# Second projection: the score row is copied out of the accumulator and the row maxima are spread over three tiles; in the tail of the edge counts the root comes later and VectorE copies the last row

## The edit

In the counts' tail the root moves behind ScalarE's fourth copy, and VectorE makes the tenth copy after its reciprocal. In the second projection ScalarE first copies the score row out of bank 5 into `sources_row`, from which the maxima read; tile 1's matrix work, which writes bank 5, waits for that copy. The first four maxima release `high(1)`; the fifth stands ahead of `low(1)`, the next four ahead of `low(2)`, the tenth behind it. `UNDER` is 4.

```diff
...
                                         act.wait_ge(s_used, t + 1)
                                         nc.scalar.activation(hot_dst[:, g * GT + q, :], far_dst[:, g * GT + q, :], ACT.Relu,
                                                              bias=ones[:, 0:1], scale=-1.0).then_inc(s_hotd, 1)
-                        act.wait_ge(s_deg, 1)
-                        nc.scalar.activation(deg[:, :], deg[:, :], ACT.Sqrt).then_inc(s_sqrt, 1)
-                        for k in range(NT):
+                        for k in range(NT - 1):
                             act.wait_ge(s_cT, k + 1)
                             nc.scalar.copy(CT[:, k, :], banks(3 * (k % 2), NP)).then_inc(s_cTe, 1)
+                            if k == 3:
+                                act.wait_ge(s_deg, 1)
+                                nc.scalar.activation(deg[:, :], deg[:, :], ACT.Sqrt).then_inc(s_sqrt, 1)
 
                     @block.vector
                     def _(dve):
...
                             v.tensor_scalar(mask[:, j, 0:NODES], C[:, j, 0:NODES], 0.0, NEGATIVE, ALU.is_equal, ALU.mult)
                         dve.wait_ge(s_sqrt, 2)
                         v.reciprocal(dinv[:, :], deg[:, :])
+                        dve.wait_ge(s_cT, NT)
+                        v.tensor_copy(CT[:, NT - 1, :], banks(3 * ((NT - 1) % 2), NP))
 
                     @block.tensor
                     def _(pe):
...
             staged = sb("staged", [P, 2 * HID])
             h1hi = [over(f"h1hi{u}", home, 0, [P, KH, P]) for u, home in enumerate(("staged", "region_p"))]
             h1lo = [over(f"h1lo{u}", home, HID, [P, KH, P]) for u, home in enumerate(("staged", "region_p"))]
-            unused2 = region_h[:, REST:REST + NP]
+            sources_row = region_h[:, REST:REST + NP]
+            unused2 = region_h[:, REST + NP:REST + 2 * NP]
             uvT2 = region_h[:2, REST + NP:REST + 2 * NP]
+            UNDER = -(-4 * HID // NP)
             hot_place = region_h[:, REST:REST + RQ * NP // 2].bitcast(bf16).rearrange(
                 "p (q j s) -> p q j s", q=RQ, s=P)
             rows2 = region_p[:2 * NT, UPPER + KH * DIM:UPPER + KH * DIM + P]
...
                         nc.scalar.copy(w2hi[:, k, :], banks(2 * (k % 2), DIM)).then_inc(s_w2h, 1)
                     high(0)
                     act.wait_ge(s_uv2t, 1)
+                    nc.scalar.copy(sources_row, banks(5, NP)).then_inc(s_uv2, 1)
                     nc.scalar.copy(uv2[:, :, :], PS[:, 4, 2 * P:2 * P + 2 * NT].rearrange("p (j c) -> p c j", c=2)).then_inc(s_uv2, 1)
                     high(1)
                     for j in range(NT):
...
                     v.tensor_copy(next_rel[:, :], first[:, :]).then_inc(s_runs, 1)
 
                     def maximum(j):
-                        link(v.tensor_tensor_reduce(out=unused2[:, 0:NODES], in0=mask[:, j, 0:NODES], in1=banks(5, NODES), scale=1.0,
+                        link(v.tensor_tensor_reduce(out=unused2[:, 0:NODES], in0=mask[:, j, 0:NODES], in1=sources_row[:, 0:NODES], scale=1.0,
                                                     scalar=NEGATIVE, op0=ALU.add, op1=ALU.max, accum_out=M2[:, j:j + 1]))
 
                     for k in range(KH):
...
                                         ALU.subtract).then_inc(s_h1l, 1)
 
                     low(0)
-                    dve.wait_ge(s_uv2t, 1)
-                    for j in range(NT):
+                    dve.wait_ge(s_uv2, 1)
+                    for j in range(UNDER):
                         maximum(j)
-                    dve.wait_ge(s_uv2, 1)
+                    dve.sem_inc(s_M2, 1)
+                    maximum(UNDER)
+                    low(1)
+                    for j in range(UNDER + 1, NT - 1):
+                        maximum(j)
+                    low(2)
+                    maximum(NT - 1)
+                    dve.wait_ge(s_uv2, 2)
                     v.tensor_scalar(u2p[:, :], uv2[:, 0, :], 1.0 - NEG_SLOPE, None, ALU.mult)
                     v.tensor_scalar(u2n[:, :], uv2[:, 0, :], NEG_SLOPE, None, ALU.mult)
                     link(v.scalar_tensor_tensor(M2[:, :], M2[:, :], NEGATIVE / 2, M2[:, :], ALU.is_gt, ALU.mult))
...
                             ins.then_inc(s_srct, 1)
                             dve.wait_ge(s_srct, r + 1)
 
-                    low(1)
                     one_hots(0)
                     for j in range(1, NT):
-                        if j + 1 < NT:
+                        if 2 < j + 1 < NT:
                             low(j + 1)
                         sources(j - 1)
                         one_hots(j)
...
 
                     for j in range(NT):
                         pe.wait_ge(s_h1l, j + 1)
+                        if j == 1:
+                            pe.wait_ge(s_uv2, 1)
                         if j >= 2:
                             pe.wait_ge(s_p2t, j - 1)
                         for k in range(KH):
...
                                                             stop=(k == KH - 1 and n == 2))
                         last.then_inc(s_p2d, 1)
                         if j == 1:
-                            pe.wait_ge(s_M2, 1)
+                            pe.wait_ge(s_M2, 2)
                             nc.tensor.transpose(banks(7, P)[:2 * NT, :], shifted2[:, :, :].rearrange("p c j -> p (c j)"),
                                                 ident[:, :]).then_inc(s_turned, 1)
                         if j:
```

## The program it belongs to

```python
h = h @ W2.T                                   # 1250 x 1024 times 1024 x 768
a_src = einsum('nhc,hc->nh', h, att_src2)      # one score per node as a source
a_dst = einsum('nhc,hc->nh', h, att_dst2)      # one score per node as a target
e = leaky_relu(a_src[src] + a_dst[dst])
m = segment_max(e, dst)                        # largest logit of each target
ex = exp(e - m[dst])
...
deg = segment_sum(ones, dst2) + 1.0            # of the relational layer's edges
dinv = rsqrt(deg)
```

## The kernel as it stood

| | |
|---|---|
| time, median of 3 executions | 2399.26 us (2398.96 to 2400.1) |
| the profiled execution's own time | 2401.71 us |
| its span, first to last instruction | 2399.9 us |
| mean granted TensorE clock | 0.972 |
| TensorE busy | 2233.2 us, 93% of the span |
| VectorE busy | 1427.7 us, 59% |
| ScalarE busy | 701.2 us, 29% |
| ScalarE's root of the degrees | 0.21 us, at 305.43 us |
| ScalarE's ten copies into CT, mean of one | 1.226 us |

### Its profile

The page is one execution under the profiler, slowest core; times in us unless marked ns, Lnnn a source line. Parts: engine busy times, 40 slices in busy tenths (PEclk is TensorE's granted clock), DMA queues, the critical chain, the costliest instruction groups (busy, mean ns, idle before and its releaser), DMA issues. The chain is left out here.

```text
span 2399.9 us, 45673 instructions
## 1 busy us (share of the span) xinstructions
PE 2233.2 (93%) x14259; PEld 1811.1 (75%) x14304; DVE 1427.7 (59%) x2090; ACT 701.2 (29%) x1000; POOL 693.6 (29%) x677
## 2 busy tenths in 40 slices
PE   6989999488888989999999999999999997999999
PEld 4666654488856777788888888888888884555788
DVE  8789979999967877534444444444444432343331
ACT  4257621255531135322222222222222210000121
POOL 0000000000017477234444444442111115777100
PEclk9999999799998999999999999999999998999999
DMA  5000011111024542435666555556555547889114
GB/s 174 1 2 0 0 47 45 67 45 45 23 56 179 200 181 75 156 119 185 198 214 211 190 197 184 200 201 220 192 197 184 196 152 288 302 273 310 64 43 121
DMA packets 134239, 343.93 MB, mean 143 GB/s; under 512 B 26487, under 2 KB 51618, under 8 KB 134040
## 3 DMA queue, kind: packets, MB, share of 16 engines
q1 hardware_dynamic: 77754, 164.21, 19.9%
q0 software_dynamic: 36512, 123.96, 15.9%
q10 hardware_dynamic: 19902, 54.81, 5.9%
HBM read 253.35 MB, written 89.56 MB: 143 GB/s over the span
## 5 line engine op out<-in xcount | busy, mean ns | idle before, releaser
L1736 PE MATMUL PS<-wparts,own 128*128 x2448 | 445.1, 340 | 0.0
L1736 PE MATMUL PS<-wparts,shared 128*128 x2448 | 441.7, 338 | 0.0
L182 POOL DMA_INDIRECT slot_of<-slot_table,slot_at x176 | 190.3, 1081 | 785.0 <-DMA slot_table<-region_x 702.0
L1736 PEld LDWEIGHTS PS<-wparts,own 128*128 128x128 f32 x2448 | 375.8, 188 | 49.6
L1736 PEld LDWEIGHTS PS<-wparts,shared 128*128 128x128 f32 x2448 | 373.8, 188 | 48.0
L1624 DVE COPY CT<-PS 128x768 f32<-128x768 f32 x136 | 129.9, 955 | 235.5 <-PE PS L1736 230.9
L1900 PE MATMUL PS<-mg,hotd 128*128 128x512 f32 x704 | 231.3, 492 | 10.5 <-DMA mg<-msg_dram,slot_of 6.6
L975 PE MATMUL PS<-region_h,region_x 128*128 128x129 f32 x1600 | 197.4, 284 | 30.8 <-DVE region_x L931 30.6
L975 PEld LDWEIGHTS PS<-region_h,region_x 128*128 128x128 f32 x1600 | 189.2, 197 | 38.7 <-issue 22.0
L1425 POOL DMA_INDIRECT edges<-h_dram,rtab x69 | 88.0, 1276 | 446.6 <-PE PS L1703 439.8
L1900 PEld LDWEIGHTS PS<-mg,hotd 128*128 128x128 f32 x704 | 135.3, 193 | 106.2 <-issue 90.2
(11 more groups left out here) (350 smaller groups left out, 3294.7 us busy)
## 6 DMA issues: line engine op xcount, KB each, us to landing
region_h<-in_L_gnn_W_rel_dram SPq DMA_DIRECT2D x34, 2304.0 KB, 12.8
msg_dram<-CT ACTq DMA_DIRECT2D x136, 384.0 KB, 2.4
msg_dram<-CT SPq DMA_DIRECT2D x54, 384.0 KB
region_p<-m_rows SPq DMA_DIRECT2D x16, 640.0 KB, 5.0
ct_dram<-CT SPq DMA_DIRECT2D x1, 6400.0 KB, 29.0
region_h<-ct_dram SPq DMA_DIRECT2D x10, 640.0 KB, 4.8
region_p<-in_L_gnn_W_dram SPq DMA_DIRECT2D x2, 3072.0 KB, 12.4
region_h<-uv_rows SPq DMA_DIRECT2D x8, 640.0 KB, 3.8
```

Source lines behind the costliest of these rows:

```text
L182: pool.indirect_dma_start(result[:, t:t + 1], None, table, bass.IndirectOffsetOnAxis(index[:, t:t + 1], 0)).then_inc(done[c % 2], 16)
L1736: last = nc.tensor.matmul(banks(PRODUCT[u], DIM)[:, a:a + w], g[u][:, k, :], w_[:, a:a + w], start=(k == 0 and n == 0), stop=(k == KD - 1 ...
```

## On the chip

The edit hardly moved the run time (-0.20%).

| | before | changed |
|---|---|---|
| median of 16 executions each | 2400.27 us | 2395.39 us |
| lowest and highest | 2397.91, 2402.58 us | 2392.86, 2398.95 us |
| ratio, 95% interval | | 0.9980 (0.9973 to 0.9987) |
| span of the profiled execution | 2399.9 us | 2395.3 us |
| its own time | 2401.71 us | 2397.09 us |

The kernel is 4.9 us faster, 0.20%. In the profile's rows the bracket at the end is the engine's idle time before the work and what ended it; "issue" there means that the profile shows nothing that it waited for. The two stretches of the profiled executions say where. The counts' tail, from the first transpose to the first matmul of the next stage, took 19.25 us (300.89 to 320.14) and takes 14.80 us (300.84 to 315.64).

The account below looks back on a forecast made before the run. The prediction took ScalarE's copies to pace the counts' tail and VectorE the second projection behind tile 1. It summed 2399.3 - 2.2 - 1.0 to about 2396.0 us, range 2393.2 to 2398.7 in 8 of 10 cases.

Parts of the forecast that it names:

- each stretch passes its gain to the end through a barrier: Counts' tail and second projection: each changed stretch ends in a barrier, so what it gains should pass to the end.
- The tail gains 2.2 us: Counts' tail: the end moves from 319.83 to about 317 to 318, 1.7 to 2.9 us less, say 2.2.
- it put the first copy at 302.9: Counts' tail: without the root in front, ScalarE's first copy starts about 302.9, when TensorE has turned one group.
- Nine copies of 1.30 us behind 302.9: Counts' tail: ScalarE's copies at 1.30 us each bring the ninth to an end near 315.5, or 316.7 with a reload.
- the forecast's 317: Counts' tail: VectorE's copy of the tenth row ends near 317 to 318.
- A reload of ScalarE's functions of about 1.2 us: Counts' tail: the root may cost a function reload amid the copies, about 1.2 us, ending the ninth near 316.7.
- VectorE's copy of the last row, about 1.5 us,: Counts' tail: VectorE copies the tenth row in about 1.5 us, ending near 317 to 318.
- TensorE's 8.49 us wait in the projection would only move: Second projection: most of TensorE's 8.49 us wait for tile 1 moves behind tile 1, from 742 to 751.
- The projection gains 1.0 us, 0.5 to 1.7: Second projection: VectorE sets the pace afterwards, so it gains 0.5 to 1.7 us, say 1.0, not 8.5.
- The forecast sum: Whole kernel: 2.2 us from the tail and 1.0 from the projection, taken off 2399.3 us.
- faster by over 0.2%: Whole kernel: outcome more than 0.2% faster than before, chance 0.16.
- within 0.2%: Whole kernel: outcome within 0.2% of the kernel before, chance 0.80.

## Afterwards

### Why the time came out below the forecast, inside its range

The main cause of the 4.9 us is the place of the root. It had stood in front of ScalarE's first copy out of the accumulator, and waited for VectorE's degrees, so the first copy started 4.66 us after the first transpose; behind the fourth copy it lets the first start after 1.35 us. That is 3.3 us. With the tail's change alone the kernel's median was 3.5 us below the kernel before, and with the root alone put back in front, the tail took 20.34 us and the kernel was 3.05 us slower than the changed one.

The rest of the tail's 4.5 us (19.25 to 14.80), 1.1 us, goes with TensorE's clock behind the wait for the first copy, and was not set apart from it by an experiment. With the root in front and the first transposes at full clock, TensorE stood 3.42 us for the first copy, and its granted clock was 0.50 over the 3.2 us that followed. In the kernel before it stood 1.97 us, and the clock over the next stretch was 0.67, with ScalarE waiting 0.70 and 0.91 us for slower transposes ahead of its third and fourth copies. In the changed kernel, without the wait, it stayed at 1.00, and twenty transposes took 2.44 us; in the one execution of the new tail that began at 0.50, it was at 1.00 from 305.2 to 310.0 us. Those stretches of the kernel before and of the changed one, in that order (columns: stretch, length, busy time and count of TensorE, its weight loads, VectorE, ScalarE, GpSimd, TensorE's granted clock, DMA share, GB/s):

```profile
306.80:312.00 5.20, 5.17 (x31) 4.93 (x31) 5.20 (x9) 3.54 (x3) 0.00 (x0) 0.67 0.03 6
```

```profile
303.40:308.70 5.30, 4.89 (x40) 4.31 (x40) 5.27 (x8) 4.86 (x7) 0.00 (x0) 1.00 0.22 36
```

Point by point:

- *That each stretch passes its gain to the end through a barrier* held: the next stage's first matmul comes 4.50 us earlier in the profiled execution (320.14 to 315.64), and the second projection's first matmul, 371 us on, still 4.59 us earlier (691.27 to 686.68).
- *The tail gains 2.2 us* is the term that was mis-sized: it measured 4.5 us in the profiled executions. Three steps of it failed. First, it put the first copy at 302.9, with the transposes at the speed that the trace of before showed, 3.95 us for twenty. In the changed kernel's trace, and in four of the five experiments, twenty took 2.40 us, and the first copy started at 302.19: 0.7 us. Second, the chain was added up wrong. Nine copies of 1.30 us behind 302.9 end at 314.6, and not near 315.5: 0.9 us. The rate itself was right: in the changed kernel the nine took 11.75 us, 1.31 each, and ended at 313.94. Third, the 2.2 was the middle between a tail with a reload of ScalarE's functions and one without, which holds about 0.6 us for a reload that never came. One execution of the new tail did start slowly, thirty transposes in 4.97 us; its tail took 16.21 us and VectorE's copy ended at 316.92. That this lies close to the forecast's 317 is luck: its first copy started at 303.40, 0.5 us later than forecast, and the slip in the chain made up for it.
- *A reload of ScalarE's functions of about 1.2 us* did not come: the root took 0.21 us, the next copy started 0.17 us behind it, and the pairs of copies kept their 2.63 us. The Trainium skill, "ScalarE activation tables: per-element evaluation and per-set limits", section "What a function is on this engine", says that two functions in different sets are one table load of 1283 ns apart, and two in one set need none. The traces agree: such a load is a row of its own there, 1.28 us long. In the kernel before one stands ahead of the square root of an earlier stage and the next only ahead of an exponential, with none at the root of the degrees between them; in the changed kernel they stand at 50.44 and 445.49 us. So the trace of before already showed that the root needs no reload:

```profile
49.60 1.28 ACT L401 ACT_TABLE_LOAD   x1
...
450.10 1.28 ACT L865 ACT_TABLE_LOAD   x1 [0.49 <-DVE region_x L923]
```

- *VectorE's copy of the last row, about 1.5 us,* took 1.49 us. It gains nothing: with ScalarE making all ten copies the tail took 14.53 us, 0.27 us less. TensorE turns the last row just as ScalarE ends its ninth copy, and ScalarE's own copy would take 1.2 us.
- *That TensorE's 8.49 us wait in the projection would only move* held, in place and size: 1.19 and 6.84 us behind tile 1, because VectorE makes the first tables after the same maxima. With five of the ten maxima left out the wait was 2.81 us and the stage 5.55 us shorter, so it is VectorE's work that sets it.
- *The projection gains 1.0 us, 0.5 to 1.7* was right in kind and somewhat high: the four kernels with the new order took 152.25 to 152.51 us, the two with the old 152.69 and 153.11, so 0.2 to 0.9 us. With the projection's change alone the kernel's ratio to before was 0.9996 (0.9987 to 1.0005), no difference that can be told. The first reduce did come 1.35 us earlier (63.30 to 61.95 us after the first matmul). What the forecast did not have is that some of the lead is given back near the end: against the kernel with the tail alone changed, it was 1.48 us at the seventh group's reduce and 0.54 us at the eighth's, as the next fences show.

The changed kernel, two rows of its timeline and two stretches (columns: stretch, length, busy time and count of TensorE, its weight loads, VectorE, ScalarE, GpSimd, TensorE's granted clock, DMA share, GB/s):

```profile
816.32 1.17 PE L1268 MATMUL PS<-region_p,region_h 128*128 128x20 bf16 x40 [1.47 <-DVE region_p L1199]
...
828.76 1.11 DVE L1207 TENSOR_REDUCE rtab<-PS 128x20 f32 x4 [1.40 <-PE PS L1268]
```

```profile
815.00:820.00 5.00, 3.68 (x49) 3.29 (x50) 4.07 (x8) 1.63 (x2) 0.00 (x0) 0.79 0.00 0
820.00:825.00 5.00, 5.00 (x27) 4.34 (x26) 5.00 (x5) 0.00 (x0) 0.00 (x0) 0.87 0.01 3
```

The same place where the tail alone is changed and the projection keeps its old order:

```profile
817.82 1.17 PE L1259 MATMUL PS<-region_p,region_h 128*128 128x20 bf16 x40 [0.59 <-DVE region_p L1189]
...
829.32 1.11 DVE L1197 TENSOR_REDUCE rtab<-PS 128x20 f32 x4 [0.47 <-PE PS L1259]
```

```profile
815.00:820.00 5.00, 4.41 (x60) 3.70 (x59) 4.24 (x7) 1.75 (x2) 0.00 (x0) 1.00 0.00 0
820.00:825.00 5.00, 5.00 (x31) 4.40 (x30) 4.83 (x6) 0.00 (x0) 0.00 (x0) 1.00 0.01 3
```

In the new order TensorE waits 1.47 us for the tables there, its clock is granted at 0.79 and 0.87 over the two stretches, and VectorE, which had waited 0.47 us for the tile that follows, waits 1.40: 0.93 us given back. The four kernels with the new order and all ten maxima wait 1.40 to 1.43 us there, the two with the old order 0.47. That the longer wait is what brings the clock down is not shown: the changed kernel had waited 1.47 us one group earlier too, ahead of 805.07, and its clock stayed at 1.00 from 805 to 815.

The forecast sum was 3.2 us against 4.9 measured: by the profiled executions the tail was worth 2.3 us more, and the projection some tenths less. By the medians the tail's change alone gave 3.5 us and the projection's alone 1.3, each with an interval of about 2 us to either side. The time, 2395.39 us, lies only 0.6 us below the forecast, and part of that is luck: the forecast started from 2399.3 us for the kernel before, whose median over more executions was 2400.27. The time sits on the edge between "faster by over 0.2%" (given 0.16) and "within 0.2%" (given 0.80): the ratio's interval reaches to both sides.

### What to carry to other kernels

A small instruction that waits for another engine costs more in front of a queue than its own length: here 0.21 us of work held ten copies and, through the accumulator, TensorE with its clock. When a wait on TensorE is to go, look whether the matmuls behind it run at a lower clock, and count that too, and before adding up, look whether the rates in the one trace at hand are those of its usual start. Add a chain of copies up again before its end goes into a sum: here the slip was 0.9 us, a fifth of the tail's gain. When one engine's wait is removed, ask which engine made it and whether its work still stands ahead of the next thing that is waited for; if so the wait comes back one step later.

### What the runs showed of the hardware

- The same transposes, behind the same work, ran at two speeds in different executions: twenty in 2.40 us in five traces at a granted clock of 1.00, and twenty in 3.95 us and thirty in 4.97 us in the other two, where it was 0.50 from 300.8 to 303.2 us. In all seven TensorE had stood 2.19 us ahead of the one matmul before them, so the length of that wait does not decide. With the new tail the slow start went with a tail 1.41 us longer (16.21 against 14.80).
- After a wait of 3.42 us TensorE was granted 0.50 of its clock, the 1.2 GHz level, in both kernels that had that wait. The Trainium skill, "TensorE: Matmul & The Clock Gate", Part 1, gives two states of the clock gate, at 1.2 and 2.4 GHz; the stretches here agree, with 0.50 and 1.00 where one level holds throughout and values between where it changes within the stretch.
- A load of ScalarE's functions is a row of its own in the trace, 1.28 us long; a square root about 256 us after the load that stood ahead of an earlier square root, with copies and other functions (Relu, Abs) between, took 0.21 us and had no load of its own.
- A row maximum took 1.46 us from the copied score row in SBUF and 1.46 us from the accumulator, so the copy of the row changed no instruction's length.
